# Attention kernel: the first four rows in another order on all engines, two gates on the output weights, and the last output quarter between two score blocks

**Profiler page.** One profiled execution on the slowest core, in us unless ns is written; L12 is line 12 of the kernel. 1 busy time (PEld: TensorE's weight loads), 2 busy tenths in 40 slices (PEclk: granted clock), 3 DMA queues, 4 the chain that ended last, 5 costly groups with the idle time before them and its releaser, 6 DMA issues.

```text
span 2079.1 us, 33841 instructions
## 1 busy us (share of the span) xinstructions
PE 2000.3 (96%) x9672; PEld 1568.9 (75%) x9672; DVE 1426.7 (69%) x2466; ACT 1353.3 (65%) x3597; POOL 1121.7 (54%) x905
## 2 busy tenths in 40 slices
PE   5779999999999999999999999999999999999997
PEld 3557777777777777777777777777877777777775
DVE  5767667667767767767767767767767766776663
ACT  2656666676676676676676676666666666667653
POOL 0545555555555555555555555555555555555552
PEclk9889999999999999999999999999999999999999
DMA  9335455455455445445445445545545545445433
GB/s 378 114 94 132 116 133 132 117 132 132 118 130 134 118 128 136 120 124 140 119 120 139 126 116 138 132 115 134 137 116 131 134 116 134 131 117 132 123 97 97
DMA packets 308322, 271.79 MB, mean 131 GB/s; under 512 B 107856, under 2 KB 271824, under 8 KB 307280
## 3 DMA queue, kind: packets, MB, share of 16 engines
q1 hardware_dynamic: 308304, 271.58, 48.6%
HBM read 86.37 MB, written 34.08 MB: 58 GB/s over the span
## 4 chain that ended last, share of the span: by engine, by line
PE 58%; ACT 12%; POOL 8%; DMA 5%; SPq 5%; issue 4%; DVE 3%; POOLq 0%; ACTq 0%; DVEq 0%
PE bank_b L393 16%; PE bank_g L393 11%; PE bank_h L393 10%; ACT qt L614 10%; PE bank_c L393 8%; POOL qt L1083 8%; PE bank_pair L463 5%; DMA q_raw<-qsq 5%; SPq L246 5%; PE bank_a L393 4%; PE bank_h L475 3%; DVE pa L841 2%; ACT pa L567 2%; PE bank_g L475 1%; DVE wo L902 0%
## 5 line engine op out<-in xcount | busy, mean ns | idle before, releaser
L1083 POOL TENSOR_TENSOR qt<-q_raw,qt 64x512 fp32r<-64x512 f32 x256 | 413.7, 1616 | 79.8 <-ACT qt L614 64.9
L393 PE MATMUL bank_g<-wo,yt 128*128 128x512 f32 x1536 | 381.8, 398 | 10.2 <-DVE wo L902 8.1
L393 PEld LDWEIGHTS bank_g<-wo,yt 128*128 128x128 f32 x1536 | 284.8, 189 | 121.2 <-issue 50.3
L393 PE MATMUL bank_h<-wo,yt 128*128 128x512 f32 x1536 | 373.6, 392 | 0.0
L393 PE MATMUL bank_b<-wq,ht 128*128 128x512 f32 x1536 | 362.2, 391 | 0.0
L393 PE MATMUL bank_a<-wq,ht 128*128 128x512 f32 x1536 | 361.4, 390 | 0.0
L614 ACT ACTIVATE qt<-q_raw 64x512 fp32r<-64x512 f32 x256 | 288.6, 1127 | 84.4 <-DMA q_raw<-qsq 82.9
L393 PEld LDWEIGHTS bank_b<-wq,ht 128*128 128x128 f32 x1536 | 289.4, 188 | 61.4
L393 PEld LDWEIGHTS bank_h<-wo,yt 128*128 128x128 f32 x1536 | 284.9, 188 | 59.2 <-issue 0.8
L393 PEld LDWEIGHTS bank_a<-wq,ht 128*128 128x128 f32 x1536 | 284.3, 188 | 56.3
L625 ACT ACTIVATE pa<-pa,neg_max 128x128 f32<-128x128 f32 x512 | 199.6, 391 | 187.1 <-DVE neg_max L846 187.0
(11 more groups left out here) (83 smaller groups left out, 2819.9 us busy)
## 6 DMA issues: line engine op xcount, KB each, us to landing
xs<-in_x SPq DMA_DIRECT2D x64, 512.0 KB, 3.8
xt<-xsq SPq DMA_DIRECT2D x256, 128.0 KB, 2.7
q_raw<-qsq SPq DMA_DIRECT2D x512, 64.0 KB, 2.1
pa<-psq SPq DMA_DIRECT2D x256, 128.0 KB, 2.9
pb<-psq SPq DMA_DIRECT2D x256, 128.0 KB, 2.6
res<-in_x SPq DMA_DIRECT2D x64, 512.0 KB, 4.0
out_y<-res SPq DMA_DIRECT2D x128, 256.0 KB, 2.2
ada_w<-in_w_ada SPq DMA_DIRECT2D x8, 1024.0 KB, 12.2
```

The source lines that it names most:

```text
L393: mm = pe.matmul(bank_ap, stationary(s, k), moving(m, k), start=(k == n_k[0] and (s, m) == PASSES[0]), stop=(k == n_k[1] and (s, m) == PAS ...
L1083: pool.tensor_tensor(qt[others, n, :, side, :], q_raw[rows, :, :].rearrange("p t j -> p j t"), qt[rows, n, :, side, :].bitcast(F32), ALU.s ...
```

**Old kernel.**

- measured time, median of 3: 2081.61 us
- profiled execution: 2080.87 us, its span 2079.1 us
- TensorE matmul busy: 2000.3 us (96%)
- VectorE / ScalarE / GpSimd busy: 1426.7 (69%) / 1353.3 (65%) / 1121.7 us (54%)
- mean granted TensorE clock: 0.989
- DMA busy, whole span: 48.6% of 16 engines

**Reference program.**

```python
proj = t_emb @ W_ada.T + b_ada
scale, shift = proj[:, :C], proj[:, C:]
h = (x - mu) * rsqrt(var + 1e-5)
h = h * (1.0 + scale[:, None, :]) + shift[:, None, :]
q = (h @ Wq.T)                      # 1024 x 1024
c_kv = h @ Wkd.T                    # 1024 -> 256
k, v = c_kv @ Wku.T, c_kv @ Wvu.T   # 256 -> 4 heads of 64 each
q = q * cos + rotate_half(q) * sin;  k = k * cos + rotate_half(k) * sin
attn = softmax(q k^T / sqrt(64))
out = x + (attn @ v) @ Wo.T         # 1024 x 1024
```

**Patch.** No instruction of arithmetic is added or removed, and no buffer changes. In the loop slot of TensorE the last output quarter `out_product(i - 3, 1, 1)` moves from behind the second score block to ahead of it. The two slots for rows 2 and 3, which ran ahead of the loop, are written out in another order; q_product(1, 1) comes before the first scores, and ckv_product(2) before scores(0, 2). The first output quarter of row 0 waits for output chunk 3 in place of the last chunk, and the second half for chunk 7. ScalarE, VectorE, GpSimd and SyncE have their instructions for the first rows in another order; the upper half of row 2's modulation goes from ScalarE to VectorE. Their loop slots stay. The diff, with part of the reordering of ScalarE, SyncE and VectorE left out:

```diff
@@ -477,8 +479,8 @@
 
             def out_product(b, n, half):
                 if live(b):
-                    if not again(b) and n == 0 and half == 0:
-                        pe.wait_ge(*split_done(CHUNKS[-1]))
+                    if not again(b) and n == 0:
+                        pe.wait_ge(*split_done(("o", 4 * half + 3)))
                     if half == 0:
                         pe.wait_ge(y_ready[0], b + 1)
                     if half == 1 or n == 1:
...
@@ -509,11 +511,36 @@
                     kv_product(0)
             ckv_in_halves(1, 0, 1)
             q_product(1, 0)
+            q_product(1, 1)
             scores(0, 0)
             kv_product(1)
             scores(0, 1)
-            q_product(1, 1)
+            ckv_product(2)
+            q_product(2, 0, range(5))
             scores(0, 2)
+            q_product(2, 0, range(5, KC))
+            scores(0, 3)
+            q_product(2, 1)
+            kv_product(2)
+            scores(1, 0)
+            pv_product(0, 0, 0)
+            scores(1, 1)
+            out_product(0, 0, 0)
+            pv_product(0, 1, 0)
+            ckv_product(3)
+            scores(1, 2)
+            q_product(3, 0)
+            scores(1, 3)
+            out_product(0, 0, 1)
+            out_product(0, 1, 0)
+            pv_product(1, 0, 1)
+            scores(2, 0)
+            kv_product(3)
+            out_product(0, 1, 1)
+            scores(2, 1)
+            q_product(3, 1)
+            scores(2, 2)
+            pv_product(1, 1, 1)
 
             def slot(i, parity):
                 out_product(i - 3, 0, 0)
...
@@ -525,14 +552,12 @@
                 pv_product(i - 2, 0, parity)
                 scores(i - 1, 0)
                 kv_product(i)
+                out_product(i - 3, 1, 1)
                 scores(i - 1, 1)
-                out_product(i - 3, 1, 1)
                 q_product(i, 1)
                 scores(i - 1, 2)
                 pv_product(i - 2, 1, parity)
 
-            for i in range(2, 4):
-                slot(i, i % 2)
             with pe.Fori(4, B, 2) as i:
                 slot(i, 0)
                 slot(i + 1, 1)
...
@@ -657,35 +682,34 @@
             split_ckvt_hi(1)
             split_chunks_hi(13, 13)
             modulate_lower(2)
-            modulate_rest(2)
             copy_scores(0, 0)
+            exps(0, 0)
+            copy_scores(0, 1)
             split_qt_hi(0, 1)
-            exps(0, 0)
             copy_v(1, 1)
-            copy_scores(0, 1)
+            exps(0, 1)
             split_chunks_hi(14, 14)
-            exps(0, 1)
             copy_scores(0, 2)
-            split_chunks_hi(15, 15)
             exps(0, 2)
             copy_scores(0, 3)
+            split_qt_hi(1, 0)
+            split_ckvt_hi(2)
             split_kt_hi(1)
...
@@ -956,63 +980,64 @@
             square_k(0)
             aggregate(2)
             turn_q(0, 0)
+            normalise(2)
             square_q(0, 0)
+            square_ckv(1)
             turn_q(0, 1)
-            square_ckv(1)
-            normalise(2)
             square_x(2)
-            split_chunk_lo(11)
             split_kt_lo(0)
             square_q(0, 1)
+            split_chunk_lo(11)
             split_chunk_lo(12)
+            modulate_upper(2)
+            split_chunk_lo(13)
+            split_h_hi(2)
             add_scores(0, 0)
+            maxima(0, 0)
             turn_k(1)
-            maxima(0, 0)
-            split_chunk_lo(13)
             add_scores(0, 1)
             square_k(1)
+            turn_q(1, 0)
             maxima(0, 1)
-            turn_q(1, 0)
+            square_q(1, 0)
+            turn_q(1, 1)
+            add_scores(0, 2)
+            maxima(0, 2)
+            square_ckv(2)
             row_stats(3)
             halves_counted(3)
-            split_h_hi(2)
-            aggregate(3)
-            square_q(1, 0)
-            add_scores(0, 2)
...
@@ -1131,29 +1156,29 @@
             pool.wait_ge(q_added[1], 1)
             split_qt_lo(0, 0)
             split_ckvt_lo(1)
+            split_h_lo(2)
             add_k(1)
-            pool.wait_ge(k_added, 2)
+            add_q(1, 0)
+            pool.wait_ge(q_added[0], 2)
             split_qt_lo(0, 1)
-            add_q(1, 0)
-            split_h_lo(2)
+            add_q(1, 1)
             inverse_deviation(3)
             normalise_probs(0, 0)
             normalise_probs(0, 1)
-            add_q(1, 1)
-            pool.wait_ge(q_added[1], 2)
+            split_ckvt_lo(2)
+            pool.wait_ge(ckvt_ready, 3)
             split_qt_lo(1, 0)
+            add_k(2)
             normalise_probs(0, 2)
             normalise_probs(0, 3)
...
```

More of the change, by code:

```diff
@@ L351, in _ @@
             load_x(3)
+            load_chunks(15, 15)
             spread_q(0, 1)
-            load_chunks(15, 16)
+            load_chunks(16, 16)
             spread_k(1)
-            load_chunks(17, 18)
+            load_chunks(17, 17)
             spread_q(1, 0)
+            spread_ckv(2)
+            load_chunks(18, 18)
             spread_p(0, 0)
-            spread_ckv(2)
             load_x(4)
+            load_mod(3)
             spread_x(3)
-            load_mod(3)
             spread_q(1, 1)
+            spread_k(2)
             spread_p(0, 1)
-            spread_k(2)
             def slot(i):
@@ L659, in _ @@
             modulate_lower(2)
-            modulate_rest(2)
             copy_scores(0, 0)
+            exps(0, 0)
+            copy_scores(0, 1)
             split_qt_hi(0, 1)
-            exps(0, 0)
             copy_v(1, 1)
-            copy_scores(0, 1)
+            exps(0, 1)
             split_chunks_hi(14, 14)
-            exps(0, 1)
             copy_scores(0, 2)
-            split_chunks_hi(15, 15)
             exps(0, 2)
             copy_scores(0, 3)
+            split_qt_hi(1, 0)
+            split_ckvt_hi(2)
             split_kt_hi(1)
-            split_qt_hi(1, 0)
             exps(0, 3)
[L675 to L678, removed]
             copy_scores(1, 0)
+            split_chunks_hi(15, 15)
             exps(1, 0)
             split_y_hi(0, 0)
-            copy_scores(1, 1)
             modulate_lower(3)
             modulate_rest(3)
+            copy_scores(1, 1)
+            split_qt_hi(1, 1)
+            copy_v(2, 0)
             exps(1, 1)
-            copy_v(2, 0)
+            split_chunks_hi(16, 17)
+            split_y_hi(0, 1)
+            split_chunks_hi(18, 18)
             copy_scores(1, 2)
-            split_y_hi(0, 1)
             def slot(i, parity):
@@ L958, in _ @@
             turn_q(0, 0)
+            normalise(2)
             square_q(0, 0)
+            square_ckv(1)
             turn_q(0, 1)
-            square_ckv(1)
-            normalise(2)
             square_x(2)
-            split_chunk_lo(11)
             split_kt_lo(0)
             square_q(0, 1)
+            split_chunk_lo(11)
             split_chunk_lo(12)
+            modulate_upper(2)
+            split_chunk_lo(13)
+            split_h_hi(2)
             add_scores(0, 0)
+            maxima(0, 0)
             turn_k(1)
-            maxima(0, 0)
-            split_chunk_lo(13)
             add_scores(0, 1)
             square_k(1)
+            turn_q(1, 0)
             maxima(0, 1)
-            turn_q(1, 0)
+            square_q(1, 0)
[3 more added lines that the diff above has]
+            square_ckv(2)
             row_stats(3)
             halves_counted(3)
-            split_h_hi(2)
-            aggregate(3)
-            square_q(1, 0)
-            add_scores(0, 2)
-            maxima(0, 2)
-            turn_q(1, 1)
             invert(0, 0)
-            split_chunk_lo(14)
-            normalise(3)
-            square_p(0, 0)
             add_scores(0, 3)
             maxima(0, 3)
-            square_ckv(2)
+            aggregate(3)
+            split_chunk_lo(14)
+            square_q(1, 1)
+            square_p(0, 0)
+            normalise(3)
             square_x(3)
             split_kt_lo(1)
-            square_q(1, 1)
             split_chunk_lo(15)
+            turn_k(2)
             invert(0, 1)
-            square_p(0, 1)
             add_scores(1, 0)
-            turn_k(2)
             maxima(1, 0)
-            add_scores(1, 1)
             square_k(2)
             turn_q(2, 0)
+            square_p(0, 1)
+            add_scores(1, 1)
             maxima(1, 1)
-            split_chunk_lo(16)
+            split_y_lo(0, 0)
             row_stats(4)
             halves_counted(4)
-            split_y_lo(0, 0)
             split_h_hi(3)
+            square_q(2, 0)
             aggregate(4)
-            square_q(2, 0)
-            invert(1, 0)
+            split_chunk_lo(16)
             turn_q(2, 1)
             split_chunk_lo(17)
+            split_chunk_lo(18)
+            invert(1, 0)
             add_scores(1, 2)
-            split_chunk_lo(18)
             normalise(4)
@@ L1141, in _ @@
             normalise_probs(0, 1)
-            add_q(1, 1)
-            pool.wait_ge(q_added[1], 2)
+            split_ckvt_lo(2)
```

(6 more changed lines are left out.)

**Outcome.** The kernel now needs 1.0% less time.

The changed kernel takes 2060.34 us (median of 4 runs, 2057.63 to 2062.31) against 2081.7 us for the kernel before (median of 4 runs), a ratio of 0.9897 with a 95% interval of 0.9879 to 0.9914. The profiled execution took 2061.16 us, its span 2059.4 us.

A forecast was written before the change was run, and what follows sets the result against it. The prediction took TensorE, 96% busy, to set the end, its work unchanged and only its gaps moved: 2081.6 - 18 (loop) - 2 (last slots) - 18 (first rows) = 2043.6 us, predicted as 2043 us, range 2026 to 2061.

The forecast's parts named there:

- The loop's term: Loop slots: moving the output quarter fills TensorE's wait for VectorE's add, 0.2 to 0.4 us per slot, 18 us over 61.
- I take half of the 38 us: Start, 61 to 165 us: 28 us of TensorE waits plus about 10 us of slow groups; 18 us taken as gain.
- the first gap: Start: TensorE's first listed wait, 6.61 us, which q_product(1, 1), 5.6 us long, was to fill.
- strongest other side: Row 2's early work on VectorE and GpSimd delays rows 0 and 1, plus a new loop wait: 2090 us; slower 0.03.
- new wait in the loop: Loop, part of the slower case: ScalarE's delayed copy turns the gap into a new wait of 0.2 us or more.
- 2 us more in the last slots: Last slots, where no kv product separates the score blocks: the moved quarter was to gain 2 us more.
- 28 us of gaps in the start: From 61 to 165 us: TensorE waits of 6.61, 5.45, 3.50, 1.57, 2.92 and 8.08 us, counted as partly fillable.

**Why the prediction held by its range and was wrong in its parts.**

The forecast was 2043 us with a range of 2026 to 2061. The median of 2060.34 us lies 0.7 us inside the range, and one of its four executions (2062.31 us) outside. The sum was of three terms: loop -18, end -2, first rows -18, in all -38; it came to -21.4 us. That it still fell into the range is in part luck: the loop gave 9 us more than forecast, which made up for some of what the first rows and the end did not give.

**The main cause: one output quarter placed ahead of the second score block of each loop slot.** A slot is one turn of the loop over the batch rows; in it, TensorE makes the first score block, the six matmuls of the kv product, then the second score block, which must wait until VectorE has added up the first. With the quarter between them, 60 slots took 27.3 us less (30.51 us each in place of 30.96), where the whole change won 19.7 us between the same two traces. With the move alone the kernel took 2054.33 us against 2081.88, more than the whole gained; with everything but the move it took 2085.29 us. The mechanism was as forecast: TensorE waited for VectorE's add with only six kv matmuls to cover it, and the other engines had slack. VectorE's wait for TensorE ahead of the cast of ht, over 300 to 1900 us, fell from 70.1 to 34.3 us, while the trace shows no wait of TensorE's matmuls in that stretch any more.

**The loop's term was mis-sized.** The prediction named 0.2 to 0.4 us per slot and took 18 us for 61 slots, 0.3 us each. It measured 0.455 us. Its own reading had the answer: it set 1.83 us, from the kv product's start to the second score block, against about 1.4 us for six matmuls without a wait, a difference of 0.43 us, and then took a value between that and the 0.21 us shown as idle. The measured stretch is 1.39 us without the wait: 0.28 us was shown as idle, and 0.16 us was the last matmul running out with nothing started behind it. The Trainium skill, in "TensorE: Matmul & The Clock Gate", section "Step-by-step: what each phase is for", says that a matmul's drain overlaps the fill of the next one in a stream, and that a single one can't hide it. The trace agrees: a wait costs the idle time plus that hidden end, 0.44 us for 0.28 shown.

**"I take half of the 38 us" for the first rows failed: they cost 3.6 us.** The prediction counted TensorE's gaps ahead of the loop and took them to be fillable, with the other chains of the first rows left as they were. Row 1's q product did fill the first gap (6.61 to 1.27 us), and the first output quarter no longer waits for the last chunk of the output weights. But these waits cover one another: row 3's q product started at 132.00 us against 139.46 before, 7.5 us ahead, and all of it went in the next wait, 8.29 us for the second attention output, and in the output group behind it, which took 5.46 us in place of 2.91 (granted clock 0.50 from 143 to 152 us). With only the waits for the output weights relaxed in the kernel before, and no order altered, the 8.08 us wait fell to 1.96 us, and the time stayed at 2082.49 against 2082.6 us, since a second wait of 3.93 us came behind it and a score block of row 2 started hardly earlier (154.25 against 154.59 us). With VectorE's split of the second attention output moved ahead in the changed kernel, the 8.29 us wait vanished and 8.54 us appeared at the next product; the time was 2061.1 us.

**What cost the first rows their 3.6 us is the place of one copy on ScalarE.** The new order put the copy of row 2's v ahead of row 1's exponentials. The copy waited 5.63 us for an attention product that now stood behind an output product, which itself had waited 7.29 us; that attention product started at 126.82 us, against 122.10 before. The exponentials started at 128.46 us, against 120.87 before, and row 1's probabilities, the last weight chunks and the next output product followed. With the exponentials and two weight splits put ahead of that copy the kernel took 2055.47 us, and the last attention product ahead of the loop started at 163.82 us, as before the change (163.92), in place of 167.48. So this gives back the loss and nothing of the 18 us: even then a wait of 4.51 us for the second attention output and a slow group behind it (4.58 us) used up the lead, and the next output group started at 147.63 us against 147.68 before. TensorE's own order, with that attention product behind the output product, is the other half of the copy's wait and was not altered in any run. The prediction's strongest other side had named a delay of rows 0 and 1, but on VectorE and GpSimd; it came through ScalarE, as a wait for an attention product. The new wait in the loop that it named besides, from a delayed copy on ScalarE, did not come.

**"2 us more in the last slots" had the wrong sign: the end took 4.0 us longer.** The quarter does cover the wait between score blocks 0 and 1 of the last row (4.33 us before), but it no longer stands between blocks 1 and 2, where no q product is left, and 2.90 us return there. Counted from the first output group behind the loop, the two kernels are level up to the last group ahead of the last attention product (36.30 us in the changed kernel, 36.39 before). The 4.0 us are lost behind it: the last score block starts 1.5 us later, behind two groups that ran at a lower clock (1.97 and 4.29 us against 1.08 and 3.03); the probabilities made from it come 1.2 us later, so the last attention product waits 2.84 us in place of 1.58, and it and the next group run for 2.9 us more at a lower clock (1.98 against 1.08 us, 7.74 against 5.77). In the trace of the changed kernel:

```profile
1999.00:2019.00 20.00, 15.92 (x64) 11.65 (x64) 11.16 (x16) 13.98 (x36) 10.93 (x9) 0.91 0.46 118
2019.00:2040.00 21.00, 17.33 (x64) 11.73 (x64) 10.68 (x16) 8.60 (x33) 4.07 (x4) 0.84 0.35 97
2040.00:2059.00 19.00, 15.14 (x52) 10.70 (x52) 2.08 (x3) 0.60 (x1) 0.00 (x0) 0.82 0.21 74
2041.00:2047.00 6.00, 5.95 (x14) 3.47 (x15) 0.69 (x1) 0.60 (x1) 0.00 (x0) 0.50 0.29 95
```

and of the kernel before, in stretches that answer to the last two:

```profile
2063.00:2079.00 16.00, 12.28 (x52) 9.13 (x52) 2.56 (x4) 0.60 (x1) 0.00 (x0) 1.00 0.23 84
2064.00:2075.00 11.00, 11.00 (x49) 8.55 (x46) 1.39 (x2) 0.60 (x1) 0.00 (x0) 1.00 0.23 84
```

The last attention product of the kernel before, with the group behind it (the same two of the changed kernel start at 2041.05 and 2042.95 us):

```profile
2063.62 1.08 PE L475 MATMUL bank_h<-pb,v 128*64 128x512 f32 x4 [1.58 <-DMA pb<-psq]
2064.63 5.77 PE L393 MATMUL bank_g<-wo,yt 128*128 128x512 f32 x24
```

The columns of the stretches are stretch, length, busy time of PE, PEld, DVE, ACT and POOL, then the granted clock, the DMA share and GB/s. The clock is 0.82 in the last long stretch in place of 1.00, and 0.50 from 2041 to 2047 us, right behind the wait of 2.84 us. With the old order put back behind the loop only, the rest of the change kept, that part took 56.82 us against 60.51 in the traces; the median went only from 2060.34 to 2058.43 us, so the size is known to some 2 to 4 us and no better. All four traces with the quarter moved behind the loop have a longer end (by 2.1 to 4.5 us), a last wait of 2.25 to 2.94 us and a group of 24 that takes 6.48 to 7.84 us; all four with the old order have a last wait of 1.52 to 1.58 us and 5.77 or 5.78 us. The old order loses clock as well, once, behind the 4.1 to 4.4 us between blocks 0 and 1 (12 matmuls in 3.79 to 4.14 us), but what waits there absorbs it. Why the clock falls behind one of these waits and not behind another, no run settles.

**What to carry to other kernels.**

In this kernel, with TensorE 96% busy, a wait of a quarter of a microsecond per turn of the loop was worth more than the 28 us of gaps in the start, of which nothing came back: 0.455 us was won in each of 60 turns, as no other wait took its place. Put work that is ready between the two halves of a pair that share a buffer, and check the turns of the loop where that work, or what used to follow, is missing. In a start-up, follow each gap to the operation that ends it on every engine's own order before counting it: of two gaps of over 8 us one was cut to 2 us and the other closed, each alone, and neither made the kernel faster, while moving one waiting copy behind ready work on ScalarE gave some 5 us. The loop's move with the old order both ahead of the loop and behind it was not run; by the traces it should be the fastest, an estimate of 163.7 + 1830.4 + 56.5 us of span, 2051 us.

**What the runs showed of the hardware.**

A wait of 0.28 us ahead of a group of matmuls cost 0.44 us, since the last matmul of the group ahead (a group of 1.55 us, in which the next can start at 1.39) was not overlapped. Behind the loop of the changed kernel, waits of 2.05, 2.90 and 2.84 us came with a granted clock of 0.91, 0.84 and 0.82 in three stretches; two groups of 12 matmuls of 512 columns took 4.29 and 4.50 us there, where they take 2.91 to 3.03 us at a clock of 1.00. Over the eight traces, a last wait of 1.52 to 1.58 us left the clock at 1.00 and one of 2.25 to 2.94 us was followed by slow matmuls. The Trainium skill, "TensorE: Matmul & The Clock Gate", section "What's actually happening", names two levels, 1.2 and 2.4 GHz. The trace agrees: the clock was 0.50 from 2041 to 2047 us and 1.00 from 2048 to 2056, and the group of 24 that lies across both took 7.74 us, against 5.77 us at a clock of 1.00. Less idle time in all at the end of the changed kernel (8.6 us against 10.5) still gave a longer end.
